# A two-layer graph network on one core: 25 tiles of each edge phase fetched by one-row transfers into two buffers, the edge phases without loops

## Chip, core and metric

The kernel runs on one core of a Trainium2 chip. The metric is the device time of one execution in microseconds. Inputs and weights lie in HBM before it starts, the output lies there at its end.

## What is computed

```python
h = relu(layernorm(x))                       # 6250 nodes x 96
# layer 0: gated messages over 106,250 edges (sorted by dst), 32 attributes each
edge_input = concat([h[src], edge_attr])
messages   = gelu(edge_input @ mW1 + mb1) @ mW2 + mb2
gates      = sigmoid(gelu(edge_input @ gW1 + gb1) @ gW2 + gb2)
aggregated = segment_sum(messages * gates, dst)
x = x + layernorm(h + gelu(concat([h, aggregated]) @ uW1 + ub1) @ uW2 + ub2) * ln_g + ln_b
# layer 1: mean and max over the same edges
h = relu(layernorm(x))
out1 = h @ W_self1 + segment_mean(h[src], dst) @ W_neigh1
out2 = h @ W_self2 + segment_max(relu(h @ W_pool + b_pool)[src], dst) @ W_neigh2
x = x + leaky_relu(batch_norm(out1) + batch_norm(out2))
```

## The kernel before

It is written engine by engine, each with a program of its own; semaphores alone tie them together. Nodes stand in 13 chunks of 512. The edges, padded to 106,496, are 832 tiles of 128, four tiles to a group: `NG` = 208 groups. There are four stretches: the nodes are prepared and a table of 192 numbers a node is stored in HBM (`table0`), edge phase 0, the nodes are updated and a second table of 193 numbers is stored (`table1`), edge phase 1, and last the outputs of the nodes.

**Gathers.** An edge phase fetches for each edge the table row of its source node. GpSimd (POOL in the profile) issues one indirect DMA a tile, 128 rows into 128 partitions of the buffer `rows`, which holds four groups (`RING`); line 581 in phase 0, line 630 in phase 1. Ahead of a group it waits for the group's node numbers (`indices`) and until the group four before it has been used: `rows_added` counts the groups that TensorE has added in phase 0, `rows_summed` those summed in phase 1.

**Rows by single transfers.** In every block of 16 groups the last tile of the last group is not gathered. Its 128 rows come one by one, each by a plain DMA, into the single buffer `direct_rows`: 76 from SyncE (SP), at most six a group (`direct0`, `direct1`), and 52 from ScalarE (ACT), four a group (in `edges0` and `edges1`), in groups 3 to 15 of the block. Each such group starts with a register load of the next node numbers (TENSOR_LOAD, line 355), and a row is a register instruction, a move and the DMA (lines 419, 488, 692, 765). Both queues issue in order: what stands behind a row waits until it is issued. Nor may a row of the next block be issued before the one buffer has been used.

**Phase 0, a group.** TensorE multiplies the attributes (line 859), adds the gathered rows with an identity matrix (887; 879 to 883 with a direct tile), and sums messages over one-hot matrices (869). ScalarE applies the gate's and the message's GELU (705, 708) and one group later the Tanh (698), which waits for VectorE's logits (1124) of the gate's GELU. VectorE makes the gate, the one-hot matrices (1143), and adds the sums into windows of `sum_feat` (1152), one and three groups later.

**Phase 1, a group.** TensorE turns the gathered rows (971), VectorE scans them for maxima (1249) with a mask that SyncE loads for every group, TensorE turns the result back (979), ScalarE keeps the segments' ends (`ends`, 772), TensorE sums rows (987) and picks ends (960), VectorE adds and maximizes into windows (1236, 1242).

**Loops.** `walk_blocks` writes the first 16 groups out and runs the rest as a hardware loop over blocks; VectorE uses `walk_edges`, a loop over four groups. Indices inside loops are computed in registers. SyncE loads node numbers, attributes or masks group by group, just ahead of use.

Of the kernel before, what the change touches and what calls it, by code (L numbers as in the profile page):

```python
# [29 lines left out]
P = 128  # L30
# [11 lines left out]
BLOCK = 16  # L42
NB = NG // BLOCK
BY_SP, BY_ACT = 6, 4
SP_ROWS = P - BY_ACT * (BLOCK - 3)
# [34 lines left out]
def walk_blocks(engine, lags, body):  # L80
    walk(engine, NG, lags, BLOCK, BLOCK, body)


def rounds(slot, turn):

    return turn * (BLOCK // RING) + slot // RING


def landed(slot, turn):


    return turn * landed_per_block(slot % RING) + 64 * (slot // RING + 1) - (16 if slot == BLOCK - 1 else 0)


def landed_per_block(ring):
    return 64 * (BLOCK // RING) - (16 if ring == RING - 1 else 0)


def walk_edges(engine, lags, body):
    walk(engine, NG, lags, RING, 2 * RING, body)  # L100
# [24 lines left out]
def gnn(nc, x, src_lanes, src_direct, dst_lanes, dst_next_lanes, dst_ext, edge_attr_t,  # L125
        mW1, mb1, mW2, mb2, gW1, gb1, gW2, gb2, uW1, ub1, uW2, ub2, ln_g, ln_b,
        W_self1, W_neigh1, W_pool, b_pool, W_self2, W_neigh2, g1, beta1, g2, beta2, out):
    with ExitStack() as ctx:  # L128
        def sb(name, shape, dt=F32):
            return ctx.enter_context(nc.sbuf_tensor(name, shape, dt))  # L130
# [136 lines left out]
        direct_loaded = sem("direct_loaded")  # L267
        sp_rows0, act_rows0 = sem("sp_rows0"), sem("act_rows0")
        sp_rows1, act_rows1 = sem("sp_rows1"), sem("act_rows1")
# [83 lines left out]
        def direct_nodes(engine, turn, first, count):  # L353

            return nc.values_load_multi_w_load_instructions(
                direct_src[0:1, bass.ds(turn * P + first, count)], engines=[engine], min_val=0, max_val=N - 1,
                skip_runtime_bounds_check_because="sources are node numbers")[1]

        def sp_share(slot):
            first = BY_SP * (slot - 3)  # L360
            return first, min(BY_SP, SP_ROWS - first)
# [12 lines left out]
        def _(sp):  # L374
# [20 lines left out]
            sp.dma_start(direct_src[:, :], src_direct).then_inc(direct_loaded, 16)  # L395
# [3 lines left out]
            def load0(step):  # L399
                at, slot, turn = step.item()  # L400
                ring = slot % RING
                if slot >= RING:
                    wait(sp, gathered[ring], landed(slot - RING, turn))
                else:
                    wait(sp, gathered[ring], turn * landed_per_block(ring))
                sp.dma_start(indices[:, ring, :], src_lanes[:, bass.ds(at * GROUP, GROUP)])\
                  .then_inc(index_loaded[ring], 16)
                wait(sp, edge_product, at - RING + 1)
                sp.dma_start(stream[:, ring, 0:P], edge_attr_t[:, bass.ds(at * P, P)])\
                  .then_inc(attr_loaded[ring], 16)  # L410

            def direct0(step):
                at, slot, turn = step.item()
                if slot >= 3:
                    first, count = sp_share(slot)
                    nodes = direct_nodes(mybir.EngineType.SP, turn, first, count)
                    wait(sp, rows_added, at - slot)
                    for i in range(count):
                        sp.dma_start(direct_rows[first + i:first + i + 1, 0:ROW0], table0[bass.ds(nodes[i], 1), :])\
                          .then_inc(sp_rows0, 16)  # L420
            for at in range(RING):
                load0(Step(0, at, BLOCK, NG))
# [13 lines left out]
            sp.wait_ge(direct_loaded, 16)  # L436
            for slot in range(RING):
                sp.wait_ge(prep_stored[slot], 16 * -(-(NCH - slot) // RING))
            direct0(Step(0, 3, BLOCK, NG))
            for slot in range(RING, BLOCK):  # L440
                load0(Step(0, slot, BLOCK, NG))
                direct0(Step(0, slot, BLOCK, NG))
            with sp.Fori(1, NB) as turn:
                for slot in range(BLOCK):
                    load0(Step(turn, slot, BLOCK, NG))
                    direct0(Step(turn, slot, BLOCK, NG))
# [15 lines left out]
            for slot in range(RING):  # L462
                sp.wait_ge(gathered[slot], NB * landed_per_block(slot))
            sp.wait_ge(sp_rows0, 16 * SP_ROWS * NB)
            sp.wait_ge(act_rows0, 16 * (P - SP_ROWS) * NB)

            def load1(step):
                at, slot, turn = step.item()
                ring = slot % RING
                if slot >= RING:  # L470
                    wait(sp, gathered1[ring], landed(slot - RING, turn))
                else:
                    wait(sp, gathered1[ring], turn * landed_per_block(ring))
                sp.dma_start(indices[:, ring, :], src_lanes[:, bass.ds(at * GROUP, GROUP)])\
                  .then_inc(index1_loaded[ring], 16)
                wait(sp, scan_done, at - RING + 1)
                sp.dma_start(stream[0:D, ring, :],
                             same_dst[bass.ds(at * CHUNK, CHUNK)].partition_broadcast(D))\
                  .then_inc(mask_loaded[ring], 16)

            def direct1(step):
                at, slot, turn = step.item()
                if slot >= 3:
                    first, count = sp_share(slot)
                    nodes = direct_nodes(mybir.EngineType.SP, turn, first, count)
                    wait(sp, rows_summed, at - slot)
                    for i in range(count):
                        sp.dma_start(direct_rows[first + i:first + i + 1, :], table1[bass.ds(nodes[i], 1), :])\
                          .then_inc(sp_rows1, 16)
            for at in range(RING):  # L490
                load1(Step(0, at, BLOCK, NG))
# [14 lines left out]
            direct1(Step(0, 3, BLOCK, NG))  # L506
            for slot in range(RING, BLOCK):
                load1(Step(0, slot, BLOCK, NG))
                direct1(Step(0, slot, BLOCK, NG))
            with sp.Fori(1, NB) as turn:  # L510
                for slot in range(BLOCK):
                    load1(Step(turn, slot, BLOCK, NG))
                    direct1(Step(turn, slot, BLOCK, NG))
# [28 lines left out]
        def _(pool):  # L542
# [31 lines left out]
            def gather0(step):  # L574
                at, slot, turn = step.item()
                ring = slot % RING
                wait(pool, index_loaded[ring], (rounds(slot, turn) + 1) * 16)
                wait(pool, rows_added, at - RING + 1)
                hold(pool, pool_passed)
                for j in range(GROUP - 1 if slot == BLOCK - 1 else GROUP):  # L580
# [769 lines left out]
```

## Time and profile before

| | us |
|---|---|
| three runs, median (lowest to highest) | 2277.95 (2277.24 to 2279.02) |
| the profiled execution, its own time | 2276.8 |
| its span, first to last instruction | 2274.9 |
| first to last gather of phase 0 | 43.6 to 1067.7 |
| first to last gather of phase 1 | 1168.2 to 2192.2 |

In the profile, an engine's name with a q behind it (SPq, ACTq) is its queue as it issues DMAs. A row of the timeline is the start, the duration, engine, line, operation, output and inputs, a count, and in brackets the idle time before it and what ended it; instructions that follow each other are merged. "issue" is time in which the engine waited for nothing that the profile shows. The profile counts 138,136 packets on SyncE's queue and 78,624 on the gathers'.

### The profile page before, as it was taken

The page shows a single profiled execution, that of the slowest core. Times are in us where ns is not written, and L with a number is a line of the kernel's source. Part 1 is how long each engine was busy: PE and PEld are TensorE (multiplying, and loading weights), DVE is VectorE, ACT ScalarE, POOL GpSimd, SP SyncE. Part 2 cuts the span into 40 slices and gives each one's busy share as a digit, 9 for nine tenths or more (in the row PEclk, how much of TensorE's full clock was granted, in tenths as well). Part 3 has the DMA queues.
Part 4 walks back from the last instruction along what each step waited for, and adds up shares of the span by engine and source line. Part 5 has one row for each costly group of instructions (what it writes and reads, how often), then busy time and mean ns, then how long its engine had stood idle before and what let it go on. Part 6 is the DMA issues. An engine that isn't in the chain of part 4 may idle for free. (4 is left out here: it accounts for less than half of the span.)

```text
span 2274.9 us, 55769 instructions
## 1 busy us (share of the span) xinstructions
PE 1627.8 (72%) x8977; PEld 1211.1 (53%) x8977; DVE 1629.9 (72%) x7013; ACT 571.5 (25%) x1706; POOL 1628.6 (72%) x1754
## 2 busy tenths in 40 slices
PE   6787777777777777777876666666666667766675
PEld 4555444444544444454546565566565556666542
DVE  6666666666666666666767877777787777778777
ACT  5222222222222222222642222222222222222213
POOL 4777777777777777775657777777777777777742
PEclk8999999999999999999878999989999998899997
DMA  6333333333333333333134444444444444444431
GB/s 202 96 93 96 94 94 93 95 94 94 94 94 94 94 94 95 94 94 92 43 95 123 121 122 121 119 124 123 120 123 120 123 124 119 124 120 121 122 93 63
DMA packets 220119, 242.27 MB, mean 106 GB/s; under 512 B 100136, under 2 KB 171452, under 8 KB 219901
## 3 DMA queue, kind: packets, MB, share of 16 engines
q0 software_dynamic: 78624, 161.55, 27.9%
q1 hardware_dynamic: 138136, 77.61, 12.6%
q10 hardware_dynamic: 3141, 1.20, 0.2%
q14 instruction: 202, 1.65, 0.2%
q8 instruction: 16, 0.26, 0.0%
HBM read 226.86 MB, written 13.26 MB: 106 GB/s over the span
## 5 line engine op out<-in xcount | busy, mean ns | idle before, releaser
L630 POOL DMA_INDIRECT rows<-table,indices x819 | 774.6, 946 | 262.2 <-issue 231.6
L581 POOL DMA_INDIRECT rows<-table,indices x819 | 774.7, 946 | 259.4 <-issue 253.3
L887 PE MATMUL ps<-rows,ident 128*128 128x384 f32 x780 | 304.6, 513 | 218.9 <-DMA rows<-table,indices 218.7
L772 ACT ACTIVATE ends<-ps,is_end 128x96 f32<-128x96 f32 x832 | 216.2, 342 | 804.2 <-PE ps L979 774.9
L1143 DVE TENSOR_SCALAR onehot<-ps,dst_rel,gate 128x128 f32<-128x128 f32 x832 | 338.5, 407 | 87.0 <-DVE gate L1133 81.9
L1249 DVE TENSOR_TENSOR_SCAN scanned<-stream,ps 96x512 f32<-96x512 f32 x208 | 252.7, 1215 | 140.5 <-PE ps L971 140.1
L1228 DVE TENSOR_SCALAR onehot<-ps,dst_rel 128x128 f32<-128x128 f32 x832 | 285.5, 344 | 85.3 <-PE ps L987 81.4
L971 PE MATMUL ps<-ident,rows 128*96 128x128 f32 x819 | 144.5, 303 | 270.4 <-DMA rows<-table,indices 246.6
L859 PE MATMUL ps<-w_edge,stream 128*128 128x384 f32 x832 | 307.4, 493 | 0.0
L887 PEld LDWEIGHTS ps<-rows,ident 128*128 128x128 f32 x780 | 132.9, 190 | 310.4 <-DMA rows<-table,indices 257.0
L960 PE MATMUL ps<-onehot,ends 128*96 128x128 f32 x1664 | 243.7, 293 | 42.3 <-ACT ends L772 41.5
L987 PE MATMUL ps<-onehot,rows 128*97 128x128 f32 x1638 | 254.3, 305 | 25.4 <-DVE onehot L1228 24.4
L971 PEld LDWEIGHTS ps<-ident,rows 128*96 128x96 f32 x819 | 88.2, 134 | 311.5 <-DMA rows<-table,indices 283.5
L960 PEld LDWEIGHTS ps<-onehot,ends 128*96 128x96 f32 x1664 | 209.3, 176 | 71.3 <-ACT ends L772 65.5
L869 PEld LDWEIGHTS ps<-onehot,edge_work 128*97 128x97 f32 x1664 | 204.3, 165 | 72.8 <-issue 35.7
L987 PEld LDWEIGHTS ps<-onehot,rows 128*97 128x97 f32 x1638 | 220.0, 189 | 33.6 <-DVE sum_feat L1236 26.4
L1152 DVE TENSOR_TENSOR sum_feat<-sum_feat,ps 97x128 f32 x832 | 233.2, 280 | 2.1 <-PE ps L869 1.0
L1242 DVE TENSOR_TENSOR max_feat<-max_feat,ps 96x128 f32 x832 | 230.9, 278 | 1.0 <-DVE max_feat L1242 0.2
L1236 DVE TENSOR_TENSOR sum_feat<-sum_feat,ps 97x128 f32 x832 | 229.1, 275 | 0.4 <-issue 0.3
L869 PE MATMUL ps<-onehot,edge_work 128*97 128x128 f32 x1664 | 218.1, 274 | 6.3 <-DVE sum_feat L1152 4.4
L705 ACT ACTIVATE edge_work<-ps 128x384 f32<-128x384 f32 x208 | 102.1, 491 | 474.3 <-PE ps L887 441.4
L859 PEld LDWEIGHTS ps<-w_edge,stream 128*128 128x128 f32 x832 | 160.0, 193 | 109.0 <-issue 4.2
(123 smaller groups left out, 1384.6 us busy)
## 6 DMA issues: line engine op xcount, KB each, us to landing
stream<-same_dst SPq DMA_DIRECT2D x208, 192.0 KB
rows<-table,indices POOLq DMA_INDIRECT x1638
direct_rows<-table SPq DMA_DIRECT2D x988, 0.8 KB
direct_rows<-table SPq DMA_DIRECT2D x988, 0.8 KB
stream<-in_edge_attr_t SPq DMA_DIRECT2D x208, 64.0 KB
direct_rows<-table ACTq DMA_DIRECT2D x676, 0.8 KB
direct_rows<-table ACTq DMA_DIRECT2D x676, 0.8 KB
indices<-in_src_lanes SPq DMA_DIRECT2D x416, 2.0 KB
```

What stands on the lines that cost most here:

```text
L581: nc.gpsimd.indirect_dma_start(rows[:, ring, j * ROW0:(j + 1) * ROW0], None, table0[:, :], bass.IndirectOffsetOnAxis(ap=indices[:, ring, j ...
L630: nc.gpsimd.indirect_dma_start(rows[:, ring, j * ROW1:(j + 1) * ROW1], None, table1[:, :], bass.IndirectOffsetOnAxis(ap=indices[:, ring, j ...
L859: last = nc.tensor.matmul(ps[:, 2 * (slot % 2) + j, 0:2 * ROW0], stream[:, ring, 0:P], w_edge[:, 2 * j:2 * j + 2, :].rearrange("p t f -> p ...
L869: last = nc.tensor.matmul(ps[0:D + 1, 4 + slot % 2, j * P:(j + 1) * P], msg[:, slot % 2, j, :], onehot[:, slot % 2, j, :], start=True, sto ...
L887: last = nc.tensor.matmul(ps[:, 2 * (slot % 2) + j, 0:2 * ROW0], ident[:, :], rows[:, ring, 2 * j * ROW0:2 * (j + 1) * ROW0], start=False, ...
L960: last = nc.tensor.matmul(ps[0:D, 6 + slot % 2, j * P:(j + 1) * P], ends[:, slot % 2, j, :], onehot[:, slot % RING, j, :], start=True, sto ...
L971: last = nc.tensor.transpose(ps[0:D, slot % 2, j * P:(j + 1) * P], tile1(slot, j)[:, D + 1:ROW1], ident[:, :])
L987: last = nc.tensor.matmul(ps[0:D + 1, 4 + slot % 2, j * P:(j + 1) * P], tile1(slot, j)[:, 0:D + 1], onehot[:, slot % RING, j, :], start=Tr ...
L1143: last = nc.vector.tensor_scalar(onehot[:, slot % 2, j, :], columns_ps, dst_rel[:, bass.ds(at * GROUP + j, 1)], gate[:, slot % 2, j:j + 1] ...
L1152: nc.vector.tensor_tensor(window, window, ps[0:D + 1, 4 + slot % 2, j * P:(j + 1) * P], ALU.add)\
L1228: last = nc.vector.tensor_scalar(onehot[:, slot, j, :], columns_ps, dst_rel[:, bass.ds(at * GROUP + j, 1)], None, ALU.is_equal)
L1249: nc.vector.tensor_tensor_scan(scanned[:, slot % 2, :], stream[0:D, slot, :], ps[0:D, slot % 2, :], 0.0, ALU.mult, ALU.max).then_inc(scan_ ...
```

## The change

- `DIRECT` lists 25 groups a phase, 8 or 9 apart (8, 16, ... 195, 204), whose last tile comes by single rows: 56 from SyncE, 72 from ScalarE. The last tile but one of all has only 10 edges; SyncE fetches these (`fetch_tail`), and the last tile, which is padding alone, is not fetched.
- `direct_rows` has two buffers, with semaphores for each. The rows of a direct group are spread over the groups since the last one, ending two groups before use (`LEAD`), 8 or 9 a group on ScalarE, 7 on SyncE, 12 and 9 ahead of the first. Node numbers are loaded 24 at a time (`PER_LOAD`) from a small ring of three lists. ScalarE issues up to three rows of a group (`EARLY`) ahead of its Tanh or `ends`, the others behind.
- Node numbers and, in phase 0, attributes are loaded for four groups in one DMA, two such quads ahead; masks still group by group.
- `walk_edges` has no loop any more and all engines use it: all 208 groups are written out, so indices and waits are constants.

```diff
-BLOCK = 16
-NB = NG // BLOCK
-BY_SP, BY_ACT = 6, 4
-SP_ROWS = P - BY_ACT * (BLOCK - 3)
+QUAD = 4
+LEAD = 2
+N_DIRECT = 25
+DIRECT = [(NG - 4) * (n + 1) // N_DIRECT for n in range(N_DIRECT)]
+TAIL_ROWS = E - (EPAD - 2 * P)
+SP_ROWS, ACT_ROWS, PER_LOAD, EARLY = 56, 72, 24, 3
...
 def walk_edges(engine, lags, body):
-    walk(engine, NG, lags, RING, 2 * RING, body)
+    for s in range(NG + lags):
+        body(Step(s // RING, s % RING, RING, NG))
+def tiles_gathered(at):
+    return GROUP - (2 if at == NG - 1 else 1 if at in DIRECT else 0)
+def direct_in_work(at):
+    n = next((n for n, group in enumerate(DIRECT) if at < group - LEAD), None)
+    if n is None:
+        return None
+    first = DIRECT[n - 1] - LEAD if n else 0
+    return n, at - first, DIRECT[n] - LEAD - first
+def share(rows, step, steps):
+    return rows * step // steps, rows * (step + 1) // steps
...
-        direct_rows = sb("direct_rows", [P, ROW1])
-        direct_src = sb("direct_src", [1, NB * P], I32)
-        indices = sb("indices", [P, RING, GROUP], I32)
+        direct_rows = sb("direct_rows", [P, 2, ROW1])
+        direct_src = sb("direct_src", [1, 3, P], I32)
+        tail_src = sb("tail_src", [1, TAIL_ROWS], I32)
+        indices = sb("indices", [P, 4 * QUAD, GROUP], I32)
...
+        def fetch_direct(engine, kind, step, phase, rows, first, landing, part=None):
+            at = step.item()[0]
+            work = direct_in_work(at)
+            if work is None:
+                return
+            n, k, steps = work
+            table, width = ((table0, ROW0), (table1, ROW1))[phase]
+            low, high = share(rows, k, steps)
+            if part == 0:
+                high = min(high, low + EARLY)
+            if part == 1:
+                low = min(high, low + EARLY)
+            for i in range(low, high):
+                if i % PER_LOAD == 0:
+                    if i == 0:
+                        wait(engine, direct_loaded[phase][n % 3], 16 * (n // 3 + 1))
+                        if n >= 2:
+                            wait(engine, (rows_added, rows_summed)[phase], DIRECT[n - 2] + 1)
+                        hold(engine, sp_passed if engine is nc.sync else act_passed)
+                    count = min(PER_LOAD, rows - i)
+                    nodes[kind] = nc.values_load_multi_w_load_instructions(
+                        direct_src[0:1, n % 3, first + i:first + i + count], engines=[kind], min_val=0, max_val=N - 1,
...
+                to = first + i
+                engine.dma_start(direct_rows[to:to + 1, n % 2, 0:width],
+                                 table[bass.ds(nodes[kind][i % PER_LOAD], 1), :]).then_inc(landing[n % 2], 16)
...
+            def load0(step):
+                at, slot, turn = step.item()
+                if at % QUAD == 0 and at // QUAD + 2 < NG // QUAD:
+                    wait(sp, rows_added, at - QUAD)
+                    load_indices(at // QUAD + 2, index_loaded)
+                    load_attributes(at // QUAD + 2)
+                work = direct_in_work(at)
+                if work and work[1] == LEAD + 2 and work[0] + 2 < N_DIRECT:
+                    wait(sp, rows_added, DIRECT[work[0] - 1] + 1 if work[0] else 0)
+                    load_sources(work[0] + 2, 0)
+                fetch_direct(sp, mybir.EngineType.SP, step, 0, SP_ROWS, 0, sp_rows[0])
+                if at == NG - 1 - LEAD:
+                    fetch_tail(0)
+            walk_edges(sp, 0, load0)
...
             def edges0(step):
-                if (c := step.item(0)) and c[1] >= 3:
-                    at, slot, turn = c
-                    first = SP_ROWS + BY_ACT * (slot - 3)
-                    nodes = direct_nodes(mybir.EngineType.Activation, turn, first, BY_ACT)
-                    wait(act, rows_added, at - slot)
-                    for i in range(BY_ACT):
-                        act.dma_start(direct_rows[first + i:first + i + 1, 0:ROW0], table0[bass.ds(nodes[i], 1), :])\
-                          .then_inc(act_rows0, 16)
+                if step.item(0):
+                    fetch_direct(act, mybir.EngineType.Activation, step, 0, ACT_ROWS, SP_ROWS, act_rows[0], 0)
                 if (c := step.item(1)):
                     at, slot, turn = c
                     wait(act, logits_done, at + 1)
...
+                if step.item(0):
+                    fetch_direct(act, mybir.EngineType.Activation, step, 0, ACT_ROWS, SP_ROWS, act_rows[0], 1)
```

Two places in the order of the instructions show it. On GpSimd, phase 0, at the end of the first block of 16 groups before, each row is a tile's gather (or as many as the count says), with the waits that stand ahead of it:

```order
L581 DMA rows<-table,indices 128x192 [waits index_loaded2,rows_added]
L581 DMA rows<-table,indices 128x192 x3
L581 DMA rows<-table,indices 128x192 [waits index_loaded3,rows_added]
L581 DMA rows<-table,indices 128x192 x2
L73 UNCONDITIONAL_BRANCH
```

And now around group 8, the first direct one:

```order
L628 DMA rows<-table,indices 128x192 [waits index_loaded1,rows_added]
L628 DMA rows<-table,indices 128x192 x3
L628 DMA rows<-table,indices 128x192 [waits index_loaded2,rows_added]
L628 DMA rows<-table,indices 128x192 x2
L628 DMA rows<-table,indices 128x192 [waits index_loaded2,rows_added]
```

The group with three gathers came once in 16 groups ahead of a branch; it comes every 8 or 9 now, no branch stands there, and one wait on node numbers serves four groups.

On ScalarE in phase 0, before, one step: the two GELUs, the load of four node numbers, four rows (a register instruction, ISA, and a DMA each), the Tanh:

```order
L705 ACTIVATE edge_work<-ps 128x384 [waits logits_done,rows_added]
L708 ACTIVATE edge_work<-ps 128x4x96 [waits summed]
L355 TENSOR_LOAD direct_src
L692 ISA
L692 DMA direct_rows<-table 1x192
L692 ISA
L692 DMA direct_rows<-table 1x192
L692 ISA
L692 DMA direct_rows<-table 1x192
L692 ISA
L692 DMA direct_rows<-table 1x192
L698 ACTIVATE tanh<-logit,b_gate 128x4 [waits gate_done,logits_done]
```

And now a step in which a list of 24 is loaded, as far as the first row behind the Tanh:

```order
L748 ACTIVATE edge_work<-ps 128x384 [waits logits_done,rows_added]
L751 ACTIVATE edge_work<-ps 128x4x96 [waits summed]
L391 TENSOR_LOAD direct_src [waits direct_loaded1]
L395 ISA
L395 DMA direct_rows<-table 1x192
L395 ISA
L395 DMA direct_rows<-table 1x192
L395 ISA
L395 DMA direct_rows<-table 1x192
L739 ACTIVATE tanh<-logit,b_gate 128x4 [waits gate_done,logits_done]
L395 ISA
L395 DMA direct_rows<-table 1x192
```

Three rows stand ahead of the Tanh where four stood, and five or six follow it, ahead of the next group's GELUs, where none stood; a load comes three times in 8 or 9 steps, not in 13 of 16.

## Rows read from the trace of the kernel before

**Rows 1.** The page: busy time, share and instructions of each engine; GB/s in 40 slices.
```profile
PE 1627.8 (72%) x8977; PEld 1211.1 (53%) x8977; DVE 1629.9 (72%) x7013; ACT 571.5 (25%) x1706; POOL 1628.6 (72%) x1754
...
GB/s 202 96 93 96 94 94 93 95 94 94 94 94 94 94 94 95 94 94 92 43 95 123 121 122 121 119 124 123 120 123 120 123 124 119 124 120 121 122 93 63
```

**Rows 2.** Waits of GpSimd: us in total, times, longest us.
```profile
POOL rows L630 <- issue: 231.6, 760, 0.3
...
POOL rows L630 <- PE ps L987: 7.9, 26, 0.3
```

**Rows 3.** Timeline of GpSimd: first and last gather of both phases.
```profile
43.63 1.23 POOL L581 DMA_INDIRECT rows<-table,indices  x1 [10.09 <-issue]
...
1066.73 0.95 POOL L581 DMA_INDIRECT rows<-table,indices  x1 [0.30 <-issue]
...
1168.25 1.11 POOL L630 DMA_INDIRECT rows<-table,indices  x1 [12.93 <-DMA table<-rows]
...
2191.24 0.95 POOL L630 DMA_INDIRECT rows<-table,indices  x1 [0.30 <-issue]
```

**Rows 4.** Waits of TensorE for gathered and for direct rows.
```profile
PE ps L971 <- DMA rows<-table,indices: 246.6, 165, 2.9
...
PE ps L971 <- DMA direct_rows<-table: 22.9, 13, 2.5
...
PE ps L879 <- DMA direct_rows<-table: 19.6, 13, 2.0
```

**Rows 5.** Timeline of ScalarE, one step of phase 0 (the fourth row is left out).
```profile
613.39 0.49 ACT L705 ACTIVATE edge_work<-ps 128x384 f32<-128x384 f32 x1 [3.47 <-PE ps L887]
...
614.14 0.46 ACTq L692 DMA_DIRECT2D direct_rows<-table  x1
...
614.76 0.22 ACTq L692 DMA_DIRECT2D direct_rows<-table  x1
...
615.14 0.22 ACTq L692 DMA_DIRECT2D direct_rows<-table  x1
...
615.84 0.30 ACT L698 ACTIVATE tanh<-logit,b_gate 128x4 f32<-128x4 f32 x1 [1.58 <-issue]
```

**Rows 6.** Lines 355, 692: ns min/median/max; SPq loads four (659 us), six numbers.
```profile
L355 ACTq TENSOR_LOAD <-direct_src x338: 479/484/518, 63.3 to 2191.7; - x169
...
L355 SPq TENSOR_LOAD <-direct_src x1: 467/467/467, 659.2 to 659.2; - x1
...
L355 SPq TENSOR_LOAD <-direct_src x2: 888/1164/1439, 603.6 to 608.8; - x2
...
L692 ACTq DMA_DIRECT2D direct_rows<-table x676: 223/224/502, 64.0 to 1069.4; - x169
```

**Rows 7.** Timeline of ScalarE, phase 1: the `ends` copies, the first row.
```profile
1511.31 1.04 ACT L772 ACTIVATE ends<-ps,is_end 128x96 f32<-128x96 f32 x4 [4.15 <-PE ps L979]
1512.40 0.46 ACTq L765 DMA_DIRECT2D direct_rows<-table  x1
```

**Rows 8.** Timeline of SyncE's queue, phase 0: six rows, two loads.
```profile
599.92 2.37 SPq L419 DMA_DIRECT2D direct_rows<-table  x6
602.55 0.36 SPq L406 DMA_DIRECT2D indices<-in_src_lanes  x1
603.10 0.36 SPq L409 DMA_DIRECT2D stream<-in_edge_attr_t  x1
```

**Rows 9.** Timeline of VectorE, phase 0: the first logit of two steps.
```profile
600.56 0.26 DVE L1124 CUSTOM_DVE_ANT_0 edge_work<-edge_work,ps 128x96 f32<-128x96 f32 x1
...
604.59 0.26 DVE L1124 CUSTOM_DVE_ANT_0 edge_work<-edge_work,ps 128x96 f32<-128x96 f32 x1
```

**Rows 10.** Timeline at the end of phase 0: TensorE, ScalarE, VectorE.
```profile
1070.75 0.91 PE L879 MATMUL ps<-rows,ident 128*128 128x384 f32 x2 [1.31 <-DMA direct_rows<-table]
...
1072.35 0.49 ACT L705 ACTIVATE edge_work<-ps 128x384 f32<-128x384 f32 x1 [2.30 <-PE ps L883]
...
1080.13 0.71 DVE L1152 TENSOR_TENSOR sum_feat<-sum_feat,ps 97x128 f32 x2
```

More of the change, by code:

```diff
@@ L412, in direct0 @@
[L412 to L420, printed above, removed]
@@ L434, in _, with fetch_tail @@
             sp.dma_start(same_dst.rearrange("(p t) -> p t", p=P), same).then_inc(same_stored, 16)
-            sp.wait_ge(direct_loaded, 16)
             for slot in range(RING):
                 sp.wait_ge(prep_stored[slot], 16 * -(-(NCH - slot) // RING))
[L439 to L446, printed above, removed]
+            def fetch_tail(phase):
+                table, width = ((table0, ROW0), (table1, ROW1))[phase]
+                buffer = N_DIRECT % 2
+                sp.wait_ge((rows_added, rows_summed)[phase], DIRECT[N_DIRECT - 2] + 1)
+                sp.wait_ge(tail_loaded, 16)
+                hold(sp, sp_passed)
+                last = nc.values_load_multi_w_load_instructions(
+                    tail_src[0:1, :], engines=[mybir.EngineType.SP], min_val=0, max_val=N - 1,
+                    skip_runtime_bounds_check_because="sources are node numbers")[1]
+                for i in range(TAIL_ROWS):
+                    sp.dma_start(direct_rows[i:i + 1, buffer, 0:width], table[bass.ds(last[i], 1), :])\
+                      .then_inc(tail_rows[phase], 16)
+            def load0(step):
[12 more added lines that the diff above has]
+            walk_edges(sp, 0, load0)
             for to, of in ((w_u1_h[0:D, :], uW1[0:D, :]), (w_u1_h[D:D + 1, :], as_row(ub1)),
@@ L462, in _, with load_mask @@
             for slot in range(RING):
[L463 to L475, printed above, removed]
-                wait(sp, scan_done, at - RING + 1)
[L477 to L489, printed above, removed]
+                sp.wait_ge(gathered[slot], landed(NG - RING + slot))
+            sp.wait_ge(rows_added, NG)
+            def load_mask(at):
+                wait(sp, scan_done, at - RING + 1)
+                sp.dma_start(stream[0:D, at % RING, :],
+                             same_dst[at * CHUNK:(at + 1) * CHUNK].partition_broadcast(D))\
+                  .then_inc(mask_loaded[at % RING], 16)
+            for quad in range(2):
+                load_indices(quad, index1_loaded)
+            for n in range(2):
+                load_sources(n, 1)
             for at in range(RING):
-                load1(Step(0, at, BLOCK, NG))
+                load_mask(at)
             sp.wait_ge(ones_made, GROUP)
@@ L758, in edges1 @@
             def edges1(step):
-                if (c := step.item(0)) and c[1] >= 3:
-                    at, slot, turn = c
-                    first = SP_ROWS + BY_ACT * (slot - 3)
-                    nodes = direct_nodes(mybir.EngineType.Activation, turn, first, BY_ACT)
-                    wait(act, rows_summed, at - slot)
-                    for i in range(BY_ACT):
-                        act.dma_start(direct_rows[first + i:first + i + 1, :], table1[bass.ds(nodes[i], 1), :])\
-                          .then_inc(act_rows1, 16)
+                if step.item(0):
+                    fetch_direct(act, mybir.EngineType.Activation, step, 1, ACT_ROWS, SP_ROWS, act_rows[1], 0)
                 if (c := step.item(1)):
@@ L873, in edges0 @@
                     at, slot, turn = c
[L874 to L883 removed]
+                    bank = 2 * (slot % 2)
```

192 lines of the change are left out of this document (103 added, 89 removed).

## The prediction

> **What bounds the kernel now.** The page comes first: GpSimd is busy 72% of the span, TensorE 72% and VectorE 72% [rows 1], which names nobody. The waits of GpSimd do [rows 2]: in the second edge phase 232 us of "issue" (nothing that the profile shows) lie between its gathers, and 7.9 us in which it waited for TensorE to free a buffer; in the first no such wait is listed. Its timeline shows why: a gather takes 0.95 us, 0.30 us of issue ahead of it, to the very end of a phase [rows 3]. From 43.63 to 1066.73 us there are 818 steps of 1.2507 us, from 1168.25 to 2191.24 us 818 of 1.2506 us. So each edge phase is 819 gathers on one queue, 2 x 1024 of 2275 us, and all else follows: TensorE waits for gathered rows [rows 4], ScalarE for TensorE [rows 5].
>
> **Gathers taken away.** 13 of 832 tiles a phase come by one-row transfers now, 25 will, and the last tile but one by its 10 live rows, while the last (padding alone) is no longer fetched: 805 gathers instead of 819. 28 fewer in both phases x 1.2506 us = **-35.0 us**, if GpSimd stays the one that everybody waits for. The gathers that stay are the same instruction with the same addresses known beforehand, so I leave 1.25 us as it is; the ends of the present blocks of 63 gathers show no gap that could be won.
>
> **One-row transfers on ScalarE's queue.** This is the price. A phase has 25 x 72 = 1800 rows there instead of 13 x 52 = 676, and the queue is in order: whatever it issues delays the Tanh and GELUs behind it, and behind them VectorE's logits and one-hots, TensorE's sums and row adds, and so the freeing of gather buffers. From the rows of one step [rows 5]:
> - A row costs 0.38 us of queue (614.76 to 615.14). The first of a run costs 0.62, its transfer taking 0.46 instead of 0.22 us.
> - From the gate GELU at 613.39 to the Tanh at 615.84 are 2.45 us: 1.76 for four rows, 0.48 for the load of four node numbers [rows 6], about 0.10 for its address, and 0.11 left for dispatch.
> - A load of 24 numbers is not in the trace. Four take 0.47 to 0.48 us, six 0.89, and six that begin half-way into 16 bytes 1.44 [rows 6]. So it goes by pieces of four numbers, a further piece 0.89 - 0.47 = 0.42 us: 24 aligned numbers are 0.48 + 5 x 0.42 = **2.58 us**. Bounds: 0.48 (as four) and 6 x 0.48 = 2.90 (six loads of four). I take 2.58, nearest to the aligned six, and 0.07 us of gaps.
> - The change splits each step's 8 or 9 rows into 3 ahead of the Tanh and the rest behind it. A second run behind one Tanh is not in the trace either. Its first row costs between 0.38 us (warm) and 0.62 us. I take warm, since only a Tanh of 0.30 us lies between, while ahead of every first row of before stand two GELUs, a load and some 3 us; both ends are kept.
>
> Sum for the first phase: 25 tiles x (72 x 0.38 + 3 x 2.65 = 35.3) = 883 us, and 202 steps x (0.24 for a first row, 0.11 and about 0.10 for dispatch) = 91 us, together **974 us**. GpSimd needs for the same 202 groups (202 x 4 - 24) x 1.2507 = **981 us**. ScalarE's queue fits, by 7 us of 981. In the second phase four `ends` copies stand in place of Tanh and GELU; from the first of them to the first row pass 1.09 us [rows 7], 0.48 of it the load and most of the rest register work for indices that become constants. The rows behind them and the next step's first three run together, one first row a step: I take the same 0.45 us a step, so 974 us again.
>
> Steps with a load last some 6.4 us, the others 3.8; four gather buffers let the consumer fall behind by that much. For what they don't absorb I add 2 us a phase, an estimate between 0 and 6.
>
> **SyncE's queue** gets 56 rows a tile. Six rows and the start of the next load took 2.63 us, another kind of load 0.55 [rows 8]: 1400 rows x 0.44 = 616 us, number loads 25 x (2.58 x 2 + 0.89 + 0.2) = 156, 208 masks and 52 index loads at 0.55 = 143, sources 14: 929 us, where GpSimd needs 1007 for the whole phase. In the first, 52 attribute loads stand in place of the masks. It has room. Fewer and wider index and attribute loads save queue time that nobody waits for: 0.
>
> **Loops written out.** Register work between VectorE's instructions goes. Its step of 4.03 us, when it catches up [rows 9], is already shorter than the 4.84 us that 805 gathers leave to a group, so 0, as is what the other engines save.
>
> **Two buffers, and loads two groups early.** TensorE waited 13 times in each phase for the single buffer's rows, 20 and 23 us [rows 4]; GpSimd, up to four groups ahead, felt none of it. That gain is 0 but for the ends. There the last gather ends at 1067.68 and the last window add some 13 us later, 1.31 us of it a wait for direct rows [rows 10]. After the change that goes, but the last group, of two gathers, comes 2.5 us behind its forerunner, and VectorE needs 4 us a group. I take -1 us a phase (-2.5 to +1).
>
> At the start SyncE loads 512 KB of attributes instead of 256 ahead of the tables: 256 KB at the 202 GB/s of the first slice [rows 1] are 1.3 us if the tables wait for it, 0 if not; I take 0.
>
> **Sum.** -35 - 2 + 4 = -33 us on the profiled 2276.8 us (span 2274.9 and 1.9 around it): **2244 us**. The median shown is 1.15 us above that run.
>
> **Rivals.**
> 1. *The second run of rows starts cold.* 202 x 0.24 = 48 us more on ScalarE's queue in the first phase: 1022 us where GpSimd has 981, so ScalarE binds. Five more groups at some 4.1 us bring the last gate GELU to 1043 us behind the first gather; it is at 1072.35 - 43.63 = 1029 now [rows 10]. So +14 us there, -17 in the second phase: **2274** (2262 to 2282). For it: every first row of a run in the trace is cold ([rows 5, 7]; median 0.22, longest 0.50 us [rows 6]). Against: nothing shows what makes it cold.
> 2. *Slower: ScalarE's queue overflows.* Rival 1 with dearer loads, six times 0.48 = 2.90 us: 75 x 0.32 = 24 us more a phase, 1046 us in the first (+38) and 998 in the second; with the five groups behind it that is 1018 where 1029 stand now (-10): **2305** (2285 to 2320). With a cold second run it is slower by over 0.2% from a load of about 2.7 us on; with a warm one from about 3.1. For it: 35 us a tile hang on a queue that is 99% full, and a twenty-sixth tile would not fit. Against: the aligned six took 0.89, not 0.96.
> 3. *A load costs by the number, not by the piece.* 0.89 / 6 = 0.15 us a number gives 3.55 us for 24: 75 x 0.97 = 73 us more, 1047 against 981 in both phases; with five groups behind it, 1067 for 1029, so +38 each: **2353**. Against: four take 0.12 each, and alignment alone moves six from 0.89 to 1.44. The Trainium skill (Runtime: NRT & Kernel Launch, "Instruction fetch mechanics") speaks for this rival and against the change: it puts a register load at about 200 ns for each register, also in bulk, though for loads from HBM. The trace disagrees for these: four registers took 484 ns. By that rule 24 would be 4.8 us and the sum some 94 us worse again in each phase.
> 4. *The change does not do what it says*: SyncE or the transfers come late, groups wait for direct rows and gather buffers stay full; the gain is used up, about 2278.
>
> **How the numbers follow.** A measurement of this kernel tells 0.2%, 4.6 us, from no change. Forecast (gathers bind, 2238 to 2258; a cheap load belongs here too, 2241): 0.48. Rival 1: 0.21, of which 0.12 below the bound and 0.09 within it. Rival 2: 0.19. Rival 3: 0.07. Rival 4: 0.05, within. Faster 0.60, same 0.14, slower 0.26. The range starts at 2238 (35 + 2 and a better end) and ends at 2308, in rival 2, leaving out its upper part and rival 3.
>
> **What would show it.** Right: 805 gathers a phase, still 1.25 us apart, GpSimd without waits for `rows_added` or `rows_summed`; loads of 24 near 2.6 us; the first row behind a Tanh near 0.22 us. Rival 1: that row at 0.46, and GpSimd waiting for TensorE in the first phase alone. Rivals 2 and 3: loads of 2.9 us or more, GpSimd waiting in both phases, ScalarE's queue without a gap. Rival 4: TensorE waiting for `direct_rows`. If gathers were further apart than 1.25 us with no wait between, the whole sum would be wrong.

## The result, and the profile after

| | before | after |
|---|---|---|
| runs side by side, median (lowest to highest), us | 2278.45 (2277.24 to 2279.02) | 2245.72 (2243.59 to 2246.22) |
| span of the profiled execution | 2274.9 | 2244.2 |
| gathers in a phase | 819 | 805 |

The ratio is 0.9852, 95% interval 0.984 to 0.9865: 33 us less, where 2244 us had been forecast.

GpSimd comes first again. Its timeline after the change (start, duration, engine, line; in brackets the idle time ahead), first and last gathers of both phases, and the one irregular place between them:

```profile
43.95 1.23 POOL L628 DMA_INDIRECT rows<-table,indices  x1 [10.08 <-issue]
...
1049.57 0.95 POOL L628 DMA_INDIRECT rows<-table,indices  x1 [0.30 <-issue]
...
1152.93 1.11 POOL L677 DMA_INDIRECT rows<-table,indices  x1 [12.84 <-DMA table<-rows]
...
1208.25 0.94 POOL L677 DMA_INDIRECT rows<-table,indices  x1 [1.71 <-issue]
...
2159.76 0.95 POOL L677 DMA_INDIRECT rows<-table,indices  x1 [0.30 <-issue]
```

From 43.95 to 1049.57 us are 804 steps of 1.2508 us, as before [rows 3]; in phase 1 there are 804 of 1.2523 because of one gap of 1.4 us more. GpSimd is still what sets the pace of both phases. Its waits, and TensorE's for gathered rows (total, times, longest):

```profile
POOL rows L628 <- issue: 255.0, 804, 10.1
POOL rows L677 <- issue: 246.0, 802, 1.7
...
PE ps L1019 <- DMA rows<-table,indices: 181.9, 131, 3.0
PE ps L915 <- DMA rows<-table,indices: 158.6, 140, 3.0
```

The 43 us of TensorE's waits for `direct_rows` [rows 4] are gone; it still waits for gathered rows, but 131 times where it was 165 in phase 1. Lateness now lies at ScalarE: its gate GELU (line 748) is late for "issue" 57 times, that is without waiting for another engine, while its own queue still issues rows, where no such wait was listed before.

```profile
ACT edge_work L748 <- PE ps L932: 380.7, 143, 5.6
ACT edge_work L748 <- issue: 181.7, 57, 4.4
ACT ends L809 <- issue: 130.8, 30, 7.5
```

Lines 391 and 395 answer to [rows 6] (min/median/max in ns): the loads of node numbers and the rows.

```profile
L391 SPq TENSOR_LOAD <-direct_src x150: 772/1591/1852, 43.9 to 2116.4; - x150
L391 ACTq TENSOR_LOAD <-direct_src x150: 1656/1674/1919, 50.9 to 2125.9; - x150
...
L395 ACTq DMA_DIRECT2D direct_rows<-table x3600: 217/222/540, 52.8 to 2139.1; - x190
```

A load of 24 numbers takes 1.67 us on ScalarE; 2.58 had been forecast. And a step of phase 0 answers to [rows 5]:

```profile
218.50 0.30 ACT L739 ACTIVATE tanh<-logit,b_gate 128x4 f32<-128x4 f32 x1 [0.47 <-issue]
218.63 2.12 ACTq L395 DMA_DIRECT2D direct_rows<-table  x6
220.85 0.49 ACT L748 ACTIVATE edge_work<-ps 128x384 f32<-128x384 f32 x1 [2.06 <-PE ps L932]
221.02 0.22 ACTq L395 DMA_DIRECT2D direct_rows<-table  x1
...
221.40 0.60 ACTq L395 DMA_DIRECT2D direct_rows<-table  x2
222.20 0.30 ACT L739 ACTIVATE tanh<-logit,b_gate 128x4 f32<-128x4 f32 x1 [0.47 <-DVE logit L1172]
224.04 2.35 ACTq L395 DMA_DIRECT2D direct_rows<-table  x6
226.49 0.49 ACT L748 ACTIVATE edge_work<-ps 128x384 f32<-128x384 f32 x1 [4.00 <-issue]
```

Six rows take 2.12 us behind a Tanh, and 2.35 with a load (from 222.21 to 223.88) ahead of them. So the first row of a run is "warm" (0.22 us) behind a Tanh, a GELU or a copy; it is "cold" (0.45 us or more) only behind a register load: 150 of the 3600 rows on ScalarE are cold, one for each of its 150 loads. In the kernel before every run stood behind a load, so the trace could not show this.

Where the 30.8 us of the span went, stage by stage (a phase is from its first gather's start to its last's; the update is from the last window add of phase 0 to the first gather of phase 1):

| stage | before | after | difference |
|---|---|---|---|
| start | 43.63 | 43.95 | +0.3 |
| phase 0 | 1023.10 | 1005.62 | -17.5 |
| to its last window add | 14.11 | 13.11 | -1.0 |
| node update | 87.41 | 90.25 | +2.8 |
| phase 1 | 1022.99 | 1006.83 | -16.2 |
| its end and the outputs | 83.69 | 84.40 | +0.7 |

Two questions were left: how much room ScalarE's queue has (the prediction said 7 us of 981), and where the 2.8 us of the node update come from.

### The profile page after: what moved, and what is told of

It is laid out like the page before. It is cut to its first block and busy times, and to the rows that moved or that the text cites. A ratio compares the mean times of both kernels' runs of the same rounds, so it can differ in the third digit from the quotient of the medians.

```text
span 2244.2 us, 55506 instructions
## 1 busy us (share of the span) xinstructions
PE 1650.3 (74%) x9003; PEld 1223.4 (55%) x9003; DVE 1627.5 (73%) x7012; ACT 571.2 (25%) x1705; POOL 1601.7 (71%) x1726
## 5 line engine op out<-in xcount | busy, mean ns | idle before, releaser
L677 POOL DMA_INDIRECT rows<-table,indices x805 | 761.1, 946 | 259.5 <-issue 246.0
L628 POOL DMA_INDIRECT rows<-table,indices x805 | 761.3, 946 | 255.3 <-issue 255.0
L1007 PE MATMUL ps<-onehot,ends 128*96 128x128 f32 x1664 | 255.7, 302 | 112.5 <-ACT ends L809 100.3
L915 PE MATMUL ps<-rows,ident 128*128 128x384 f32 x416 | 188.1, 534 | 159.0 <-DMA rows<-table,indices 158.6
L1007 PEld LDWEIGHTS ps<-onehot,ends 128*96 128x96 f32 x1664 | 216.6, 182 | 145.7 <-ACT ends L809 132.1
L908 PE MATMUL ps<-onehot,edge_work 128*97 128x128 f32 x1664 | 223.0, 278 | 55.1 <-DVE sum_feat L1200 50.3
L1172 DVE CUSTOM_DVE_ANT_0 edge_work<-edge_work,ps 128x96 f32<-128x96 f32 x832 | 161.4, 249 | 140.8 <-ACT edge_work L748 137.3
L1035 PE MATMUL ps<-onehot,rows 128*97 128x128 f32 x1612 | 249.8, 305 | 17.2 <-DVE onehot L1276 15.9
L1019 PEld LDWEIGHTS ps<-ident,rows 128*96 128x96 f32 x806 | 93.7, 140 | 218.4 <-DMA rows<-table,indices 215.0
```

Source lines behind the costliest of these rows:

```text
L628: nc.gpsimd.indirect_dma_start(rows[:, slot, j * ROW0:(j + 1) * ROW0], None, table0[:, :], bass.IndirectOffsetOnAxis(ap=indices[:, at % (4 ...
L677: nc.gpsimd.indirect_dma_start(rows[:, slot, j * ROW1:(j + 1) * ROW1], None, table1[:, :], bass.IndirectOffsetOnAxis(ap=indices[:, at % (4 ...
L908: last = nc.tensor.matmul(ps[0:D + 1, 4 + slot % 2, j * P:(j + 1) * P], msg[:, slot % 2, j, :], onehot[:, slot % 2, j, :], start=True, sto ...
L1007: last = nc.tensor.matmul(ps[0:D, 6 + slot % 2, j * P:(j + 1) * P], ends[:, slot % 2, j, :], onehot[:, slot, j, :], start=True, stop=True)
L1019: last = nc.tensor.transpose(ps[0:D, slot % 2, j * P:(j + 1) * P], tile1(at, j)[:, D + 1:ROW1], ident[:, :])
L1035: last = nc.tensor.matmul(ps[0:D + 1, 4 + slot % 2, j * P:(j + 1) * P], tile1(at, j)[:, 0:D + 1], onehot[:, slot, j, :], start=True, stop= ...
```

## The experiments

All kernels are edits of the changed kernel but one. The comparison is the ratio to the kernel before on the same chip; the changed kernel's is 0.9852.

**Only the number of gathers.** 13 tiles a phase, with all else of the change.

```diff
-N_DIRECT = 25
+N_DIRECT = 13
```

> The changed kernel with 13 direct tiles a phase as before, but two buffers, 56 and 72 rows, loads for four groups and phases written out; 817 gathers a phase (the kernel before has 819, the changed one 805). Theory (only the number of gathers counts): 24 x 1.25 = 30 us slower than the changed kernel, about 2276, 2 us under the kernel before. Rival (the written-out phases, the two buffers or the wider loads bring a part of the gain): clearly below 2270.

Measured: 2273.82 us, ratio 0.9983 (0.9974 to 0.9992). Against 0.9852 that is 0.0131 x 2278 = 30 us for 24 gathers: 1.24 each. This kernel still has 4 gathers fewer than the kernel before, which are 5 us, and is 4 us faster by the ratio (2 to 6 by its interval). So the written-out phases, the second buffer and the wider loads bring 1 us together at the most.

**Only the loops written out**, on every engine, in the kernel before.

```diff
 def walk_blocks(engine, lags, body):
-    walk(engine, NG, lags, BLOCK, BLOCK, body)
+    for s in range(NG + lags):
+        body(Step(s // BLOCK, s % BLOCK, BLOCK, NG))
...
-            with sp.Fori(1, NB) as turn:
+            for turn in range(1, NB):
```

> The kernel before with its edge phases written out without loops on every engine, nothing else; 819 gathers a phase. Theory: no difference, 2278 plus or minus 2, gathers 1.25 us apart. Rival (register work for indices cost time, or instructions that are fetched once only cost some): more than 4.6 us either way.

Measured: 2278.9 us, ratio 1.000 (0.9991 to 1.0009). No difference, as expected.

**Three tiles more.**

```diff
-N_DIRECT = 25
+N_DIRECT = 28
```

> The changed kernel with 28 direct tiles a phase instead of 25, nothing else; 6 gathers fewer. Theory (ScalarE's queue had room, because a load of 24 numbers costs 1.67 us and only a row behind a load is cold): 28 x (72 x 0.379 + 3 x 1.94) + 202 x 0.28 = 984 us of queue in a phase where the gathers need (808 - 27) x 1.251 = 977, so the gathers still bind or all but bind: 6 x 1.25 = 7.5 us less than the changed kernel, about 2238, at most 2246. Rival (the sum of the prediction, a queue 99% full at 25 tiles): 28 x 35.3 + 91 = 1079 us, about 80 us too much in each phase, some 2400.

Measured: 2288.37 us, ratio 1.0048 (1.0035 to 1.0062): slower than the kernel before, with 34 gathers fewer. Both expectations miss, the theory by 50 us, the prediction's sum by 110. GpSimd's waits, and the place where ScalarE's first and last rows of each phase stand:

```profile
POOL rows L628 <- issue: 289.7, 802, 10.1
POOL rows L677 <- issue: 262.0, 800, 4.1
...
L395 ACTq DMA_DIRECT2D direct_rows<-table x2016: 222/223/539, 52.1 to 1065.9; - x184
L395 ACTq DMA_DIRECT2D direct_rows<-table x2016: 217/217/529, 1200.3 to 2194.3; - x184
```

In phase 0 the rows span 1014 us, in phase 1 994, where the gathers of the same groups need 977; GpSimd waits 35 us more than in the changed kernel in phase 0 and 16 us more in phase 1. The queue binds, and its timeline gives the prices:

```profile
399.88 0.30 ACT L739 ACTIVATE tanh<-logit,b_gate 128x4 f32<-128x4 f32 x1 [0.47 <-DVE logit L1172]
400.01 4.59 ACTq L395 DMA_DIRECT2D direct_rows<-table  x7
...
406.05 0.30 ACT L739 ACTIVATE tanh<-logit,b_gate 128x4 f32<-128x4 f32 x1 [0.47 <-DVE logit L1172]
406.18 2.50 ACTq L395 DMA_DIRECT2D direct_rows<-table  x7
408.78 0.49 ACT L748 ACTIVATE edge_work<-ps 128x384 f32<-128x384 f32 x1 [2.44 <-issue]
...
410.13 0.30 ACT L739 ACTIVATE tanh<-logit,b_gate 128x4 f32<-128x4 f32 x1 [0.47 <-DVE logit L1172]
```

A step of ten rows, from one Tanh to the next, is 4.08 us; ten rows at 0.38 are 3.8, so all else of a step costs 0.3. The step ahead of it, with the same ten rows and a load, is 6.17: a load costs 2.09, of which 1.67 are the load itself and 0.23 the cold row behind it. By these prices (a row 0.381, a load 2.07, a step 0.30) 28 tiles are 28 x 33.6 + 61 = 1002 us, between what the two phases took.

**More rows on ScalarE.**

```diff
-SP_ROWS, ACT_ROWS, PER_LOAD, EARLY = 56, 72, 24, 3
+SP_ROWS, ACT_ROWS, PER_LOAD, EARLY = 36, 92, 24, 3
```

> The changed kernel with 92 rows of each direct tile from ScalarE and 36 from SyncE instead of 72 and 56: ScalarE's queue is overfull on purpose. Theory (rows at 0.379 us, a load of 24 at 1.94 with the cold row behind it, 0.28 us a step for the rest): 25 x (92 x 0.379 + 7.5) + 202 x 0.28 = 1117 us in each phase where the gathers need 981: TensorE, then GpSimd wait for ScalarE in both phases, some 125 us more a phase, about 2495. Rival (the prices of the prediction: 2.58 for a load, 0.45 a step): 25 x (35.0 + 10.2) + 91 = 1221 us, about 2705. If ScalarE's queue were not what limits the number of rows: 2246.

Measured: 2536.7 us, ratio 1.1137 (1.1117 to 1.1158). The rows span 1137 us in phase 0, and 1117 in phase 1:

```profile
L395 ACTq DMA_DIRECT2D direct_rows<-table x2300: 222/223/523, 52.3 to 1189.4; - x192
```

2300 x 0.381 + 75 x 2.07 + 25 x 1.9 (loads of 20) + 61 = 1140. The prices, settled with this run at hand, fit phase 0 and are 2% too high for phase 1; those of the prediction give 1221. The 2495 expected was 40 us short for two reasons: the queue of phase 0 took 20 us more than the 1117 reckoned, and what a queue has too much over the 981 us of gathers comes back nearly in full as GpSimd's stalls, its idle time beyond the usual 0.30 us a gather (153 and 135 us), where 11 us a phase had been taken off.

**Smaller loads.**

```diff
-SP_ROWS, ACT_ROWS, PER_LOAD, EARLY = 56, 72, 24, 3
+SP_ROWS, ACT_ROWS, PER_LOAD, EARLY = 56, 72, 8, 3
```

> The changed kernel with node numbers loaded 8 at a time instead of 24, on both queues; 25 tiles, 805 gathers. Theory: a load of 8 takes about 0.75 us, 1.1 with its address and its cold row, nine of them a tile: 25 x (72 x 0.381 + 9 x 1.1) + 63 = 996 us on ScalarE's queue against 981 of gathers: a little overfull, 10 to 25 us a phase, 2265 to 2295, so that the size of the loads alone decides whether the change wins. Rival 1 (prices of the prediction: 0.48 + 0.42, and 0.45 a step): 25 x (27.4 + 9 x 1.2) + 91 = 1046, about 2375. Rival 2 (loads cost by the number alone, so nine small ones cost what three large ones do, the cold rows aside): 903 + 6 x 0.3 x 25 = 948, no change, 2246.

Measured: 2261.93 us, ratio 0.9919 (0.9899 to 0.9939): 0.0067 x 2284 = 15 us slower than the changed kernel (8 to 23 by the two intervals), a little under the range expected; the queue's first to last row took 989 us in phase 0 and 982 in phase 1, not 996. GpSimd's stalls are 7.8 and 4.3 us, where the changed kernel has 1.4 in all. The loads:

```profile
L391 ACTq TENSOR_LOAD <-direct_src x450: 716/827/977, 51.1 to 2150.9; - x150
L391 SPq TENSOR_LOAD <-direct_src x350: 684/780/952, 44.2 to 2133.1; - x175
```

Eight numbers take 0.78 us on SyncE, less than six, which took 0.89 at the least in [rows 6]. The prediction had read six as "four and a further piece" and so 0.42 us for a piece of four. Between eight and 24 a further four cost (1.67 - 0.83) / 4 = 0.21.

**Two tiles more.**

```diff
-N_DIRECT = 25
+N_DIRECT = 27
```

> The changed kernel with 27 direct tiles a phase instead of 25; 4 gathers fewer. Prices of ScalarE's queue as the runs with 25, 28 and 92 rows show them: a row 0.381 us, a load of 24 numbers with its address and the cold row behind it 2.06 us, 0.31 us a step. Theory: 27 x (72 x 0.381 + 3 x 2.06) + 202 x 0.31 = 971 us where 202 groups need 978 of gathers: it just fits, 2246 - 5 = 2241, at most 2246 if the steps with loads are not all absorbed. Rival (the sum of the prediction): 27 x 35.3 + 91 = 1044 us, 66 too much in each phase: some 2370.

Measured: 2256.42 us, ratio 0.9891 (0.9875 to 0.9907). It beats the kernel before, but not the changed one; the expected 2241 is missed by 10 us by the medians, 14 by the ratio. The stalls are not spread out, though. GpSimd in phase 1:

```profile
1202.19 0.94 POOL L677 DMA_INDIRECT rows<-table,indices  x1 [0.30 <-issue]
1205.75 0.94 POOL L677 DMA_INDIRECT rows<-table,indices  x1 [2.62 <-issue]
...
1214.71 0.95 POOL L677 DMA_INDIRECT rows<-table,indices  x1 [4.26 <-issue]
```

These two are 6.3 of its 6.4 us of stalls in this phase, and in phase 0 one that ends at 98 us is 4.4 of some 8; all three lie at groups 9 and 10, counted from 0. The rest of phase 0 lies mainly at groups 25 and 55 (0.7 and 2.2 us). Ahead of them the first tile's 72 rows stand in five steps, 14 a step. The stall of the changed kernel at 1208 us, at group 11, has nearly the same place.

**The other shares with 28 tiles.**

```diff
-N_DIRECT = 25
+N_DIRECT = 28
...
-SP_ROWS, ACT_ROWS, PER_LOAD, EARLY = 56, 72, 24, 3
+SP_ROWS, ACT_ROWS, PER_LOAD, EARLY = 60, 68, 24, 3
```

> The kernel with 28 direct tiles, but 60 rows of each from SyncE and 68 from ScalarE instead of 56 and 72. Theory (with 28 tiles it was ScalarE's queue alone that was overfull): 28 x (68 x 0.381 + 3 x 2.06) + 63 = 962 us of queue against 977 of gathers; SyncE, which waited some 270 us for buffers with 28 tiles, takes 28 x 4 x 0.42 = 47 us more. So the gathers bind again: 7.5 us under the changed kernel, 2238. Rival (three more tiles cost TensorE, VectorE or the DMA rings as such): as with 56 and 72, some 2288.

Measured: 2250.78 us, ratio 0.9856 (0.9841 to 0.987), where the same 28 tiles with 56 and 72 rows gave 1.0048. Four rows of each tile, moved from ScalarE to SyncE, are worth 0.0192 x 2280 = 44 us. So it was ScalarE's queue, neither the tiles as such nor the transfers, which are as many. The 7.5 us of six gathers were expected, and are given back: 4.2 and 6.4 us of stalls, all in the first 25 of 208 groups.

**The first tile spread out.** The direct groups are moved so that the first tile's rows have as many steps as the others'.

```diff
-DIRECT = [(NG - 4) * (n + 1) // N_DIRECT for n in range(N_DIRECT)]
+DIRECT = [LEAD + (NG - 4 - LEAD) * (n + 1) // N_DIRECT for n in range(N_DIRECT)]
```

> The changed kernel, unaltered, as the measure for the three that run beside it on the same chip. Theory: 0.985 of the kernel before; GpSimd with one stall of some 1.4 us, in phase 1 before the first direct group.

> The changed kernel with its 25 direct groups moved (10, 18, 26, ... 204 instead of 8, 16, 24, ... 204), so that the first tile's rows are spread over 8 groups like all others, not over 6. Theory (the one stall in phase 1 comes from 12 rows a group on ScalarE ahead of the first direct group): no stall at all, 1.4 us less than the changed kernel. Rival (the stall belongs to the start of the phase, whatever is issued there): a stall of 1 us or more again.

> 28 direct tiles, 60 rows from SyncE and 68 from ScalarE, and the direct groups moved in the same way (9, 16, 23, ... 204). Theory (with 28 tiles and these shares the 10.6 us of stalls lay nearly all ahead of the first direct groups, where 14 rows a group stood on ScalarE's queue): less than 2 us of stalls a phase, 6 gathers fewer than the changed kernel, 5 to 9 us less than it, a ratio to the kernel before of 0.981 to 0.983. Rival (a queue at 98% stalls everywhere, wherever the first group is): stalls as before, no gain over the changed kernel.

Measured on one chip: the changed kernel 2250.34 us, ratio 0.9855 (0.984 to 0.987); 25 tiles spread out 2249.0, 0.985 (0.9836 to 0.9863); 28 tiles spread out, with 60 and 68 rows, 2239.97, **0.9815** (0.9801 to 0.9828). The gain of 1.4 us with 25 tiles can't be told from nothing in the time, but the longest wait can be told: 2.0 us in the changed kernel's phase 1, then 0.3, which is the usual distance between two gathers. These are the two lines, the changed kernel's first:

```profile
POOL rows L677 <- issue: 246.8, 803, 2.0
...
POOL rows L677 <- issue: 245.2, 803, 0.3
```

With 28 tiles:

```profile
POOL rows L628 <- issue: 254.4, 802, 10.1
POOL rows L677 <- issue: 244.1, 800, 0.3
...
ACT edge_work L748 <- issue: 433.7, 159, 4.8
```

No stall in either phase, 802 gathers at 1.251 us, though the gate GELU is now late for its own queue in 159 of 208 groups: a queue at some 960 of 977 us (an estimate by the prices above) is enough if no stretch is overfull. This version beats both kernels, the changed one by 0.004 x 2280 = 9 us.

**The clock in the node update.** TensorE's granted clock (PEclk, the last column but two) in the changed kernel at the end of phase 0:

```profile
1060.00:1062.00 2.00, 1.76 (x6) 0.43 (x4) 1.24 (x6) 0.00 (x0) 0.00 (x0) 0.67 0.09 29
1062.00:1064.00 2.00, 1.27 (x2) 0.68 (x3) 0.64 (x6) 0.00 (x0) 0.00 (x0) 0.50 0.01 4
1064.00:1066.00 2.00, 2.00 (x3) 0.57 (x2) 0.00 (x0) 0.59 (x1) 0.00 (x0) 0.50 0.00 0
1066.00:1068.00 2.00, 2.00 (x6) 0.88 (x5) 0.00 (x0) 0.06 (x1) 0.00 (x0) 0.62 0.00 0
```

From 1060.7 to 1067.5 us TensorE runs at the lower of its two levels, 1.2 GHz, 4.8 us of it behind the last window add (1062.67). Up to 1059.35 us, just before, it stood idle for 2.62 us, waiting for VectorE. The same windows of the kernel before:

```profile
1078.00:1080.00 2.00, 2.00 (x6) 0.83 (x4) 0.87 (x3) 0.00 (x0) 0.00 (x0) 0.51 0.00 0
1080.00:1082.00 2.00, 1.39 (x4) 0.57 (x4) 0.63 (x6) 0.00 (x0) 0.00 (x0) 1.00 0.00 0
```

There the clock was back at 2.4 GHz when the last window add ended, at 1080.84 us [rows 10], and the update began. To keep TensorE busy, six products that nobody reads were put into its idle time:

```diff
+            def warm(count):
+                for _ in range(count):
+                    nc.tensor.matmul(ps[:, 6, 0:2 * ROW0], ident[:, :],
+                                     w_edge[:, 0:2, :].rearrange("p t f -> p (t f)"), start=True, stop=True)
...
                     last.then_inc(summed, 1)
+                    if at >= NG - 2:
+                        warm(3 if at == NG - 2 else 2)
...
                           .then_inc(rows_added, 1)
+                    if at == NG - 1:
+                        warm(1)
```

> The changed kernel with six matrix products that nobody reads (ident by w_edge into a free bank, 128 x 384 each) at the end of phase 0: one behind the last row add, three ahead of the last sums, two behind them; the result is unchanged. Theory (the node update after phase 0 took 2.8 us more than in the kernel before because TensorE, idle for much of the end of the phase, was granted half its clock from 1060.7 to 1067 us): the clock stays at 1.00 there, the stretch from the last window add to the first gather of phase 1 is 87.5 us or less instead of 90.25, the time 2 to 3 us less, 2243. Rival (the update is slow for another reason, such as code entered after a long stretch of instructions): 90.25 as before, 2246, or up to 2 us more for the added products.

Measured: 2248.32 us, ratio 0.9845 (0.9832 to 0.9857). The clock stays up:

```profile
1060.00:1062.00 2.00, 1.57 (x5) 0.57 (x3) 2.00 (x8) 0.00 (x0) 0.00 (x0) 1.00 0.69 241
1062.00:1064.00 2.00, 1.76 (x11) 1.52 (x12) 1.26 (x5) 0.00 (x0) 0.00 (x0) 1.00 0.48 153
1064.00:1066.00 2.00, 1.85 (x5) 0.58 (x5) 1.26 (x8) 0.00 (x0) 0.00 (x0) 1.00 0.00 0
```

The update takes 87.87 us, 2.4 less, nearly the 87.5 expected; the gain in the time, 0.0007, is within the interval. In this profiled execution the gathers were 1.254 us apart, not 1.251, and the two phases 4.5 us longer than in the changed kernel's first profile, which hides 2.4 us.

**Both together.** 28 tiles spread out, 60 and 68 rows, and the products.

> The same with the six unread matrix products at the end of phase 0. Theory: 2 to 3 us less again, from the node update alone, TensorE's clock at 1.00 through it; a ratio of 0.980 to 0.982. Rival (the clock falls elsewhere instead, or the products delay the last sums): no difference.

Measured: 2237.49 us, ratio **0.9803** (0.9789 to 0.9816), the fastest here; the update 87.58 us. Against 0.9815 without the products the intervals overlap, and in that profiled execution the update took 87.92 us without them, since the half clock had ended by itself at 1058.5 us, ahead of the last window add at 1059.35. In all twelve profiles without the products TensorE is at half clock for 3.4 us or more at the end of phase 0; in the two with them it is not. Where the half clock outlasts the last window add, the update took 89.8 to 94.6 us; where it ends before (the kernel before, and 28 tiles spread out without the products) or does not come, 87.4 to 87.9. What the products do to the clock and to the update is shown; what they are worth in the time is not settled.

## Why the prediction was right, and where it was wrong

- **Gathers, -35.0:** right. 1.25 us apart as before; the phases are 33.6 us shorter, the stall of 1.4 us included, and 24 gathers taken back cost 30 us. That nothing else of the change counts (loops 0, second buffer 0) stands with the two runs that tried it.
- **A load of 24 numbers, 2.58 us:** wrong, 1.67. The mis-sized term is the 0.42 us for a further piece of four, taken from a load of six; from four numbers to eight it costs 0.34, beyond that 0.21. Six numbers, no whole number of pieces, were no neighbour of 24.
- **A load by the number (rival 3):** it fell. Four numbers take 0.12 us each, eight 0.10, 24 take 0.07. The rule of the Trainium skill quoted there (Runtime: NRT & Kernel Launch, "Instruction fetch mechanics"), some 200 ns a register, is 1.7 times what these loads show at four numbers and nearly three times at 24; they are not from HBM.
- **First rows:** the second run of rows starts warm, as taken, so rival 1 fell. But the 0.24 us for a cold first row at every step was wrong: it comes with the 75 loads of a phase only.
- **ScalarE's queue, 974 of 981 us:** mis-sized by these terms, 35.3 us a tile where it is 33.6, and 0.45 us a step where it is 0.30. For 25 tiles the prices give 25 x 33.6 + 61 = 901 us, an estimate, which leaves 80 us and not 7. "A twenty-sixth tile would not fit" is wrong by the prices (an estimate of 935 of 979 us; not run by itself): 27 tiles lose some 14 us to stalls, most of them in the first tile's stretch, and 28 are over. What the step was for, the warning that this queue ends the gain, is right: at 28 tiles the change is slower than before. Rival 2's mechanism exists, two tiles further on than it was priced.
- **SyncE's queue:** it has room, as said, and more than the 1007 - 929 = 78 us a phase of that sum. Its waits to reload a list of sources (total, times, longest), phase 0 and 1:

```profile
SPq L450 <- PE ps L921: 200.1, 22, 11.9
...
SPq L450 <- PE ps L1035: 142.6, 20, 10.8
```

- **Jitter, +2 a phase:** 0 and 1.4 us. It is no jitter of the steps with loads, but one place: the first tile, whose rows the diff puts into six steps instead of eight, and with eight it is gone.
- **Ends, -1 a phase:** -1.0 in phase 0. In phase 1, with the outputs behind it, +0.7.
- **Node update:** not in the sum, where it stood at nothing without a reason. It took 2.8 us more in the profiled execution, whose half clock reached 4.8 us into it.

The sum was -33, the span gave -30.8: gathers and jitter came out 2.6 us better than -31, the ends 1.7 worse than -2, the start 0.3 and the update 2.8 worse than 0. So the time was met by one large term that was right and small ones that were off with either sign, which is luck to that extent, while the reckoning on which the rivals' times rested charged ScalarE's queue 70 us a phase too much.

## What to carry to other kernels

Price a queue by a run in which it binds: the run with 28 tiles gave what the rows of before could only bound, and a price read from an odd-sized neighbour was off by half. When work is moved to a second queue, balance the queues and look for the stretch where most is issued in fewest steps: 44 us lay in four rows of each tile, and the last stalls went when the first tile's rows had as many steps as the others'. Past the balance the loss is steep: three tiles more turned a gain of 33 us into a loss of 10.

## What had not been expected of the hardware

- On ScalarE the first one-row DMA behind a register load takes 0.45 us and not 0.22 (150 rows of 3600, with 150 loads; 450 with 450 loads of eight numbers); behind an activation it takes 0.22.
- Eight numbers load faster (0.78 us on SyncE, the median) than six (0.89 at the least in [rows 6]).
- The gather's spacing differs between executions of one program: 1.251 us in the first profile of the changed kernel, 1.254 in the second (946 and 949 ns of it the gather itself). Over 1610 gathers that is 5 us, as much as two tiles a phase. Of the eight profiles taken in the rounds of the later experiments, all on the chip of the second, five show 1.254 and three 1.251 (27 tiles, 28 with 60 and 68 rows, 28 spread out), so the chip alone does not decide it; what does stays open.
- The end of phase 0 differs too: the same program's node update took 90.25 us in the one and 94.59 in the other, whose half clock lasted until 1075.4 us. In the kernel before with written-out loops it was 90.63, with the same time in all. That the change itself lowers the clock is therefore not shown.

```profile
1062.00:1066.00 4.00, 3.58 (x8) 1.43 (x7) 1.88 (x11) 0.00 (x0) 0.00 (x0) 0.50 0.07 24
1066.00:1070.00 4.00, 4.00 (x6) 1.47 (x5) 0.00 (x0) 0.59 (x1) 0.00 (x0) 0.50 0.00 0
1070.00:1074.00 4.00, 4.00 (x12) 2.50 (x11) 1.39 (x6) 0.59 (x1) 0.00 (x0) 0.50 0.01 4
```

These are the windows of that second profile, where TensorE is at 0.50 for twelve us on end.
